# A transformer layer's feed-forward part: batch 1's transposes moved behind a second down tile, batch 0's last norm mixed with batch 1's first splits

## The diff under test

Batch 1's first two transposes come after batch 0's second down tile and the third after its third. The second norm is cut into `add_ff`, `scale_ff` and `normalise_out`; on VectorE, batch 0's last tile is mixed with batch 1's first two splits. GpSimd does batch 1's first norm before batch 0's bias additions, and its additions for batch 1 wait for the last split. The second norm has constant tiles of its own, loaded at step 20.

```diff
+FF_CONSTS_AT = 20
+        b2_b, alpha2_b, gamma2_b = sb("b2_b", [P, D]), sb("alpha2_b", [P, D]), sb("gamma2_b", [P, D])
 # SyncE
-                if s == FF_FIRST + 10:
-                    sp.wait_ge(res_biased, QT * B)
-                    sp.dma_start(bias_b[:], b2...).then_inc(b2_loaded, 16)
+                if s == FF_CONSTS_AT:
+                    for dst, src in ((b2_b, b2), (alpha2_b, alpha2), (gamma2_b, gamma2)):
+                        sp.dma_start(dst[:], src...).then_inc(ff_consts_loaded, 16)
...
-            wait_h(sp, B - 1, QT - 1)
-            for dst, src in ((alpha_b, alpha2), (gamma_b, gamma2)):
-                sp.dma_start(dst[:], src...).then_inc(ff_consts_loaded, 16)
 # GpSimd
-            pool.wait_ge(b2_loaded, 16)
-            bias_h(0)
             for tt in range(QT):
                 rms(1, tt)
-            pool.wait_ge(ff_consts_loaded, 32)
-            for b in range(B):
-                finish_x(b)                 # x_res += gamma_b, 4 tiles
-                for n in range(QT * b, QT * (b + 1) if b < B - 1 else QT * b):
-                    ...                     # rstd, rstd2 of tile n
-                if b == 0:
-                    bias_h(1)               # h_rows += bias_b, 4 tiles
+            pool.wait_ge(ff_consts_loaded, 16 * 3)
+            for tt in range(QT):
+                bias_h(0, tt)
+            for tt in range(QT):
+                gamma_x(0, tt)
+                rms_ff(tt, tt)
+                deviation(tt, tt)
+
+            pool.wait_ge(act_lo, FC * B)
+            for tt in range(QT):
+                bias_h(1, tt)
+                gamma_x(1, tt)
 # ScalarE, after batch 0's silus and the four square(1, tt)
+            square_ff(0, 0)
+            transposed(1, 0, hT_ps[0])
+            square_ff(0, 1)
+            transposed(1, 1, hT_ps[1])
+            square_ff(0, 2)
+            transposed(1, 2, hT_ps[0])
+            square_ff(0, 3)
+            for f in range(FC):
+                silu(1, f)
 # VectorE, after batch 1's residual additions and first norm
-                for tt in range(QT):
-                    ...                     # down_ps + h_rows
-                    if b == 0 and tt < DC:
-                        transposed(1, tt, hT_ps[tt % 2])
-                    finish(b, tt)
+            dve.wait_ge(ff_consts_loaded, 16 * 3)
+            add_ff(0, 0)
+            scale_ff(0, 0)
+            normalise_out(0, 0)
+            add_ff(0, 1)
+            transposed(1, 0, hT_ps[0])
+            transposed(1, 1, hT_ps[1])
+            scale_ff(0, 1)
+            normalise_out(0, 1)
+            add_ff(0, 2)
+            transposed(1, 2, hT_ps[0])
+            scale_ff(0, 2)
+            normalise_out(0, 2)
+            add_ff(0, 3)
+
+            split_act(1, 0)
+            scale_ff(0, 3)
+            split_act(1, 1)
+            normalise_out(0, 3)
+            for f in range(2, FC):
+                split_act(1, f)
 # TensorE, after project_out(1, 0..3)
-                    if b == 0 and tt < DC:
-                        if tt >= 2:
-                            pe.wait_ge(hT_lo, DC + tt - 1)
-                        transpose_h(1, tt, hT_ps[tt % 2])
+            down_project(0, 0)
+            down_project(0, 1)
+            transpose_h(1, 0, hT_ps[0])
+            transpose_h(1, 1, hT_ps[1])
+            down_project(0, 2)
+            pe.wait_ge(hT_lo, DC + 1)
+            transpose_h(1, 2, hT_ps[0])
+            down_project(0, 3)
+            for f in range(FC):
+                up_project(1, f)
```

More of the change, by code:

```diff
@@ L197, in gnn_layer @@
         pool_h_ready = sem("pool_h_ready")
-        ff_consts_loaded, b1_loaded, b2_loaded = sem("ff_consts_loaded"), sem("b1_loaded"), sem("b2_loaded")
+        ff_consts_loaded, b1_loaded = sem("ff_consts_loaded"), sem("b1_loaded")
         raw_loaded = [sem(f"raw_loaded{i}") for i in range(RAW)]
@@ L366, in _ @@
                         load_adj_k(1, i)
-                if s == FF_FIRST + 10:
-                    sp.wait_ge(res_biased, QT * B)
-                    sp.dma_start(bias_b[:], b2.rearrange("(o n) -> o n", o=1).broadcast_to([P, D])).then_inc(b2_loaded, 16)
+                if s == FF_CONSTS_AT:
+                    for dst, src in ((b2_b, b2), (alpha2_b, alpha2), (gamma2_b, gamma2)):
+                        sp.dma_start(dst[:], src.rearrange("(o n) -> o n", o=1).broadcast_to([P, D])).then_inc(ff_consts_loaded, 16)
             sp.wait_ge(res_ready, QT * B)
@@ L374, in _ @@
             sp.dma_start(x_res[:], rows(x, 0)).then_inc(ff_x_loaded, 16)
-            wait_h(sp, B - 1, QT - 1)
-            for dst, src in ((alpha_b, alpha2), (gamma_b, gamma2)):
-                sp.dma_start(dst[:], src.rearrange("(o n) -> o n", o=1).broadcast_to([P, D])).then_inc(ff_consts_loaded, 16)
             for b in range(B):
@@ L415, in rms, with bias_h @@
                 pool.tensor_tensor(rstd[:, tt:tt + 1], mean_sq[:, tt:tt + 1], minus_half[:], ALU.pow).then_inc(rstd_ready, 1)
-            def bias_h(b):
+            def bias_h(b, tt):
                 pool.wait_ge(hT_done, DC * (b + 1))
-                for tt in range(QT):
-                    pool.tensor_tensor(h_rows[:, b, tt, :], h_rows[:, b, tt, :], bias_b[:], ALU.add).then_inc(h_biased, 1)
+                pool.tensor_tensor(h_rows[:, b, tt, :], h_rows[:, b, tt, :], b2_b[:], ALU.add).then_inc(h_biased, 1)
             def bias_x(b):
@@ L464, in _, with gamma_x @@
                     ff_split_lo(pool, W_SPLIT[s])
-            pool.wait_ge(b2_loaded, 16)
-            bias_h(0)
             for tt in range(QT):
                 rms(1, tt)
-            def finish_x(b):
+            def gamma_x(b, tt):
                 pool.wait_ge(ff_x_loaded, 16 * (b + 1))
-                for tt in range(QT):
-                    pool.tensor_tensor(x_res[:, tt, :], x_res[:, tt, :], gamma_b[:], ALU.add).then_inc(x_biased, 1)
-            pool.wait_ge(ff_consts_loaded, 32)
@@ L476, in _ @@
-            for b in range(B):
-                finish_x(b)
-                for n in range(QT * b, QT * (b + 1) if b < B - 1 else QT * b):
[L480 to L488, removed]
-                if b == 0:
-                    bias_h(1)
+                pool.tensor_tensor(x_res[:, tt, :], x_res[:, tt, :], gamma2_b[:], ALU.add).then_inc(x_biased, 1)
@@ new lines, in rms_ff, with deviation @@
+            def rms_ff(n, tt):
+                pool.wait_ge(ff_squared, n + 1)
+                pool.tensor_scalar(mean_sq[:, tt:tt + 1], sq_sum[:, tt:tt + 1], RMS_EPS, 1.0, ALU.add, ALU.mult).then_inc(ff_mean_ready, 1)
+                pool.wait_ge(ff_mean_ready, n + 1)
+                pool.tensor_tensor(rstd[:, tt:tt + 1], mean_sq[:, tt:tt + 1], minus_half[:], ALU.pow).then_inc(ff_rstd_ready, 1)
+            def deviation(n, tt):
+                pool.wait_ge(mv_ready, n + 1)
+                pool.tensor_scalar(var_eps[:, tt:tt + 1], mean_var[:, tt, 1:2], LN_EPS, 1.0, ALU.add, ALU.mult).then_inc(var_ready, 1)
+                pool.wait_ge(var_ready, n + 1)
+                pool.tensor_tensor(rstd2[:, tt:tt + 1], var_eps[:, tt:tt + 1], minus_half[:], ALU.pow).then_inc(rstd2_ready, 1)
@@ new lines, in square_ff @@
+            def square_ff(b, tt):
+                n = QT * b + tt
+                act.wait_ge(sum_ready, n + 1)
+                act.activation(down_ps[n % len(down_ps)][:, 0:D], h_rows[:, b, tt, :], ACT.Square, scale=D ** -0.5,
+                               accum_out=sq_sum[:, tt:tt + 1]).then_inc(ff_squared, 1)
+            for f in range(FC):
+                silu(0, f)
+                if FF_FIRST + f < LAST:
+                    step(FF_FIRST + f)
+            for tt in range(QT):
+                square(1, tt, wo_ps[tt])
@@ new lines, in _ @@
+            square_ff(0, 0)
[7 more added lines that the diff above has]
+                silu(1, f)
+            act.activation(warm_up[:], eps[:, 0:1], ACT.Sqrt)
+            for tt in range(QT):
+                square_ff(1, tt)
+                act.wait_ge(ff_squared, QT + tt + 1)
+                act.activation(mean_sq[:, tt:tt + 1], sq_sum[:, tt:tt + 1], ACT.Sqrt, bias=eps[:, 0:1]).then_inc(root_ready, 1)
+                act.wait_ge(mv_ready, QT + tt + 1)
+                act.activation(var_eps[:, tt:tt + 1], mean_var[:, tt, 1:2], ACT.Sqrt, bias=eps[:, 1:2]).then_inc(root_ready, 1)
@@ L724, in split_act, with add_ff, scale_ff @@
                 dve.tensor_tensor(actl[:, f, :], act_f[:, f % 2, :], acth[:, f, :].bitcast(F32), ALU.subtract).then_inc(act_lo, 1)
-            def finish(b, tt):
+            def add_ff(b, tt):
+                n = QT * b + tt
+                dve.wait_ge(down_done, n + 1)
+                dve.wait_ge(h_biased, n + 1)
+                dve.tensor_tensor(h_rows[:, b, tt, :], down_ps[n % len(down_ps)][:, 0:D], h_rows[:, b, tt, :], ALU.add).then_inc(sum_ready, 1)
+            def scale_ff(b, tt):
                 n, row, weighted = QT * b + tt, h_rows[:, b, tt, :], ctx_raw[:, tt % 2, 0:D]
```

(64 more changed lines are left out.)

## What the kernel has to compute

```python
def layer(x, adj):                      # x 16x512x384, adj 16x512x512
    q, k, v = heads(x @ wq + bq), heads(x @ wk + bk), heads(x @ wv + bv)   # 8 heads of 48
    attn = softmax(q @ k.T * 48 ** -0.5 + adj)
    x1 = rmsnorm(x + (attn @ v) @ wo + bo, alpha1, gamma1)
    ff = silu(x1 @ w1 + b1) @ w2 + b2                                      # 384 -> 1536 -> 384
    return rmsnorm(x1 + ff, alpha2, gamma2)

out = layernorm(x + layer(x, adj))      # everything float32
```

## Baseline

| | |
|---|---|
| time, median of 3 runs | 275.23 us (274.62 to 275.42) |
| profiled execution, span of the slowest core (core 4) | 274.0 us |
| spans of the eight cores | 269.8 to 274.0 us |
| mean granted TensorE clock, core 4 | 0.971 |
| busy in the span: TensorE, VectorE, ScalarE, GpSimd | 93%, 71%, 44%, 28% |
| one down tile of 36 matmuls in the chain that ended last | 6.24 us |
| core 4's up projections of batch 1, from first to last start of 108 matmuls and the waits between | 211.16 to 242.24 us |
| core 5: span; waits of TensorE after 150 us for h_rows, xTh and silu | 273.1 us; 2.2, 1.0, 2.9 and 0.3 us |

### Its profile

The page is one execution under the profiler, slowest core; times in us unless marked ns, Lnnn a source line. Parts: engine busy times, 40 slices in busy tenths (PEclk is TensorE's granted clock), DMA queues, the critical chain, the costliest instruction groups (busy, mean ns, idle before and its releaser), DMA issues. The chain is left out here.

```text
span 274.0 us, 3640 instructions; the slowest of 8 cores (269.8 to 274.0 us)
## 1 busy us (share of the span) xinstructions
PE 253.9 (93%) x1304; PEld 189.7 (69%) x1304; DVE 195.7 (71%) x392; ACT 120.9 (44%) x217; POOL 77.5 (28%) x98
## 2 busy tenths in 40 slices
PE   6789999999999999999699999996999959999990
PEld 5556756666665566675345787996999747899990
DVE  4479777878798686899894897985155689644444
ACT  3353656465645645477487565421102213341111
POOL 3002176100001035044640760463353277000000
PEclk9799999999999999999999999998899986999998
DMA  7898004012113102301214234303201040000110
GB/s 154 239 220 280 20 0 116 2 39 77 41 38 78 38 14 75 115 5 55 68 56 166 67 108 117 86 0 121 53 0 57 31 141 3 0 0 2 40 46 29
DMA packets 13857, 19.17 MB, mean 70 GB/s; under 512 B 1824, under 2 KB 10528, under 8 KB 13840
## 3 DMA queue, kind: packets, MB, share of 16 engines
q1 hardware_dynamic: 13216, 16.78, 21.8%
q0 software_dynamic: 624, 2.17, 2.5%
HBM read 17.38 MB, written 1.57 MB: 69 GB/s over the span
## 5 line engine op out<-in xcount | busy, mean ns | idle before, releaser
L683 DVE CUSTOM_DVE_ANT_0 score_ps<-score_ps,adj_q 128x512 f32<-128x512 f32 x64 | 42.9, 712 | 20.0 <-PE score_ps L869 20.0
L568 ACT ACTIVATE probs<-probs 128x512 f32<-128x512 f32 x64 | 38.4, 629 | 38.9 <-DVE probs L693 38.7
L693 DVE TENSOR_TENSOR probs<-score_ps,adj_k 128x512 f32<-128x512 f32 x64 | 41.0, 682 | 1.8 <-PE score_ps L869 1.8
L883 PE MATMUL ctx_ps<-probs,values 128*64 128x512 f32 x128 | 31.1, 606 | 0.0
L406 POOL TENSOR_TENSOR values<-values,gamma_b 128x384 f32<-128x384 f32 x8 | 8.3, 1032 | 80.6 <-ACT values L539 62.5
L724 DVE TENSOR_TENSOR actl<-act_f,acth 128x512 fp32r<-128x512 f32 x24 | 22.3, 928 | 0.8
L722 DVE CAST acth<-act_f 128x512 fp32r<-128x512 f32 x24 | 16.5, 689 | 8.4 <-ACT act_f L586 8.4
L948 PE MATMUL fill_ps<-w2h,acth 128*128 128x384 f32 x60 | 20.9, 349 | 0.0
L948 PE MATMUL fill_ps<-w2l,acth 128*128 128x384 f32 x60 | 20.8, 346 | 0.0
L948 PE MATMUL fill_ps<-w2h,actl 128*128 128x384 f32 x60 | 20.7, 344 | 0.0
L790 PE MATMUL score_ps<-xTh,w1h 128*128 128x512 f32 x48 | 19.8, 413 | 0.3 <-ACT act_f L586 0.3
(11 more groups left out here) (156 smaller groups left out, 574.7 us busy)
## 6 DMA issues: line engine op xcount, KB each, us to landing
raw_ff<-in_L_gnn_w_dram SPq DMA_DIRECT2D x12, 384.0 KB, 3.2
adj_q<-in_adj_dram SPq DMA_DIRECT2D x8, 256.0 KB, 4.6
adj_k<-in_adjT_dram SPq DMA_DIRECT2D x8, 256.0 KB, 7.0
x_in<-in_xT_dram SPq DMA_DIRECT2D x6, 256.0 KB, 9.1
x_res<-in_x_dram POOLq DMA_DIRECT2D x2, 768.0 KB, 5.3
x_res<-in_x_dram SPq DMA_DIRECT2D x2, 768.0 KB, 4.8
out_dram<-h_rows SPq DMA_DIRECT2D x8, 192.0 KB, 1.9
x_res<-in_L_gnn_wv_dram SPq DMA_DIRECT2D x1, 576.0 KB, 8.0
```

The lines of the kernel that those rows point to most:

```text
L568: act.activation(probs[:, slot, h, :], probs[:, slot, h, :], ACT.Exp).then_inc(exp_done, 1)
L683: dve.tensor_tensor_reduce(out=score_ps[u % 2][h][:], in0=score_ps[u % 2][h][:], in1=adj_q[:, i, :], scale=-1.0, scalar=BIG, op0=ALU.add, ...
L693: dve.tensor_tensor(probs[:, x_no % PROB_SLOTS, h, :], score_ps[u % 2][h][:], adj_k[:, i, :], ALU.add)\
L883: last = pe.matmul(ctx_ps[HALF * h:HALF * (h + 1), :], values[:, b, kc, 2 * pair + h, :], probs[:, x_no % PROB_SLOTS, h, :], start=(kc == ...
```

## Measured

Faster: a run takes 2.8% less time than it did.

| | before | after |
|---|---|---|
| time, median of 4 runs each | 274.93 us | 267.11 us (266.25 to 267.44) |
| ratio to before, 95% interval | | 0.9721 (0.9687 to 0.9754) |
| spans of the eight cores in the profiled execution (its time after: 266.25 us) | 269.8 to 274.0 us | 261.4 to 264.4 us |
| core 4: span, mean granted clock | 274.0 us, 0.971 | 262.8 us, 0.994 |
| stretch A, core 4 | 74.06 us | 63.50 us |

A forecast was written before the change was run, and what follows sets the result against it. TensorE was taken to set the time from batch 1's transposes on. Core 4 would lose 9.6 us, but core 5 counts: 273.1 us less 6.4 us, near 266.7 us, plus 1.2 us; predicted 267.3 us, between 264.8 and 270.3.

The forecast's parts named there:

- The total: Whole kernel: 267.3 us predicted, between 264.8 and 270.3, with a chance of 0.95 of being faster.
- 266.7 us for core 5: Slowest core after the change: from 273.1 us it loses only waits of 6.4 us, its clock staying full.
- 1.2 us between span and time: Whole kernel: 1.2 us added to the slowest core's span to get the time.
- The sum: Core 4: waits of 2.1 + 0.3 + 2.9 us and low clock of some 1.6 + 2.7 us, together 9.6 us.
- The cause of the second hole: Batch 1's up projection: VectorE's norm before the first split and splits slowed by GpSimd make TensorE wait 2.9 us.
- The slowed splits: VectorE, batch 1's splits: casts take 1.23 against 0.42 us while GpSimd runs its four bias additions.
- The cause of the first hole: Before batch 1's first transposes: 2.1 us wait for gamma's last addition; a down tile (6.24 us) put ahead removes it.
- The strongest way to end slower: Before the up projection: early constant loads and VectorE's squeezed order make TensorE wait 10 us, about 276.5 us; slower: 0.02.

## Looking back

### Why the total came out as predicted, and for another main reason

**The total: right, with errors that cancelled in part.** 267.3 us was predicted, 267.11 us measured. It rests on two readings of the profile before that held: TensorE sets the time of the feed-forward part, and the change takes away its two holes (waits of TensorE) and the low clock behind them. All 58 us from 182 to 240 us are busy at a granted clock of 1.00 on all eight cores after; before, the same windows had core 4 busy for 52.7 us, at 0.94 and 0.88. But the prediction's own terms, 266.7 us for core 5 and 1.2 us between span and time, add up to 267.9 us and not to 267.3, and no step says where the 0.6 us went. The 1.2 us was too small: in the four executions after, span and time lie 1.8 us apart. The forecast for core 5's holes was too small by 1.1 us. With both put right, 273.1 - 7.5 + 1.8 gives 267.4 us. That the forecast came within 0.2 us of the time is luck.

**The sum: right for its kind, somewhat short.** Measured from the first matmul of batch 0's first down tile to the first of batch 1's third, 9.6 us were forecast for core 4, made up of 5.3 us of waits and 4.3 us of low clock; the stretch lost 10.6 us (74.06 to 63.50). For core 5, which kept its clock, 6.4 us were forecast and 7.5 us measured (71.02 to 63.50). Most of the missing 1 us is in how the waits were read. The list of waits counts idle time from the end of a matmul, but the next one would have started before that end. Core 4's longest hole before shows it (TensorE's timeline):

```profile
221.35 0.84 PE L790 MATMUL score_ps<-xTl,w1h 128*128 128x512 f32 x3
225.05 0.80 PE L790 MATMUL fill_ps<-xTh,w1h 128*128 128x512 f32 x1 [2.85 <-ACT act_f L586]
```

The starts are 3.70 us apart, where three such matmuls take 0.68 us otherwise: 3.0 us lost, and not 2.85. An estimate in this way from the distances between all starts gives 5.9 us for core 4's three holes and 4.5 us for its low clock, together 10.4 of the 10.6 us, and 7.3 of the 7.5 us for core 5's four holes.

**The cause of the second hole: the step that failed.** This is the wait of up to 2.9 us for ScalarE's silu in batch 1's up projection. The prediction put it down to the order on VectorE, which finished batch 0's fourth norm before batch 1's first split, and to GpSimd's bias additions, which slowed the splits; it expected the mixed order and the additions' wait to remove it. With that order and that wait both undone in the kernel after, the stretch still took 63.50 us on every core: beside early constants they are worth nothing. The kernel before with nothing but own tiles and an early load for alpha2 and gamma2 waited at most 0.2 us for silu, where before it was 1.7 to 2.9 us. Before, VectorE on core 4 began batch 0's second norm only at 196.49 us, 9 us after the first down tile was done: gamma2 could be loaded only when the first norm had released its tile at 189.27 us, and VectorE then stood idle for 7.2 us until the load had landed. The first tile's norm took 8.0 us and each later one 5.7 us, against 6.2 us for a down tile, so VectorE was still behind four tiles later and began batch 1's splits 10.4 us into the up projection; after, 3.0 us.

**The slowed splits: real, and only half of it.** The rows of the profile before, 1.23 against 0.42 us for a cast beside GpSimd, were read rightly. In the kernel before, with GpSimd's additions for batch 1 made to wait for the last split and nothing else, no such wait was longer than 0.7 us and the time fell to 271.80 us. The late start and the slow splits were both needed for the hole. The prediction named the slow splits, and gave the order of the work and not the late constants as the reason for the late start.

**The cause of the first hole: failed as well.** This is the wait before batch 1's first transposes. The prediction let the additional down tile cover the wait of 2.1 us for the rows and its low clock, 3.7 us on core 4. With the transposes put back behind the first down tile the kernel took 267.37 us, the stretch 0.55 us more, and the wait was 0.9 us at most. The rows are ready earlier anyway. Before, GpSimd's bias additions had to wait for b2 and fell on VectorE's last two splits of batch 0 (175.20 to 180.19 us); with b2, alpha2 and gamma2 early and every order as before they run from 162.55 us, and the wait is 0.6 to 2.0 us over the cores in place of 1.5 to 3.3 us. In the kernel after they come behind the first norm's powers, from 184.34 us. What this place on GpSimd is worth beside early constants was not measured alone.

**The main cause**, then, is that the second norm's constants have tiles of their own and are loaded early. Alone this brings the kernel from 275.2 to 269.11 us and takes 7.3 of the 8.4 us off the stretch; the reordering with late constants leaves it at 274.23 us (before, on that chip: 276.2 us), and there b2 comes later still than before. The reordering's share on top is 1.1 us of the stretch, of which 0.55 us is the place of the transposes. The rest was not divided further.

**The strongest way to end slower: did not occur.** It feared that the squeezed order and the early loads would make TensorE wait 10 us before the up projection. The third transposed piece was split by 203.43 us and the up projection began at 206.60 us on core 4: 3.2 us to spare, where some 2 us were estimated.

**VectorE beside GpSimd.** Beside GpSimd the cast took 1.25 in place of 0.42 us and the subtraction of two SBUF tiles 1.40 in place of 0.69 us, while the addition with one input in PSUM at 186.99 us kept its 0.55 us in the middle of GpSimd's additions. The Trainium skill, page "SBUF — State Buffer", section "SBUF: two separate sides", says that VectorE and GpSimd arbitrate for one pair of SBUF ports, held for a whole instruction by a VectorE operation in a 2-port mode, or by one with two SBUF inputs where GpSimd's reads SBUF. The traces agree for the subtraction and for the addition; in which mode the cast ran no trace shows.

**The clock.** Before, every run of matmuls at half the rate in this part (starts 0.32 in place of 0.17 us apart on core 4) began within 3 us of the end of a hole, and after, without holes, the granted clock is 1.00 from 182 to 240 us. The Trainium skill, page "TensorE: Matmul & The Clock Gate", section "What's actually happening", says that TensorE's clock is throttled by default and released by activity. The traces agree with that as far as this goes, though not every hole cost clock: core 5 waited 2.9 us at one place and kept 1.00.

### What to carry to other kernels

Before reordering work around a hole, follow the late engine back to what let it start: a row that waits for a DMA of constants, on an engine that is not the bottleneck, can be the head of a delay that surfaces 25 us later as another engine's wait. A tile that is reloaded for a second use ties the load to the end of the first use; where there is room (4.5 KB in each partition here), own tiles loaded early cut the tie, and no wait of TensorE in the runs here is put down to them. And when two conditions must meet for a hole, either remedy alone will look like the cure, as early constants and waiting additions both did here, so test each in the kernel that has the other one too.

### What the runs showed of the hardware that was not expected

A wait did not always cost clock. In the kernel before, core 4 waited 2.1 us in front of the transposes and had a granted clock of 0.94 in the window from 182 to 212 us, while core 1 waited 3.1 us at the same place and kept 1.00. The wait's length alone doesn't tell the price: from batch 0's first down tile to batch 1's third, core 4 lost 10.6 us with 5.3 us of waits, and core 5 lost 7.5 us with 6.4 us of waits. After, with no waits at all in this stretch, the eight cores agree to 0.01 us over 63.5 us.
